# Second routing of a graph-network kernel: node update, row statistics and TensorE's transposes go pair by pair, on raw rows

### Which function is being tuned?

```python
def _layernorm(x, axis=-1, eps=1e-05):
    m = jnp.mean(x, axis=axis, keepdims=True)
    v = jnp.var(x, axis=axis, keepdims=True)
    return (x - m) / jnp.sqrt(v + eps)
...
    # end of the second graph layer
    z = _gcn_conv(z, edge_index, W2, b2, n)
    z = jnp.where(z >= 0, z, prelu_a[None, :] * z)
...
    # second mixture, h = _layernorm(x)
    logits = x @ gate_w + gate_b
    probs = jax.nn.softmax(logits, axis=-1)
    idx = jnp.argmax(probs, axis=-1)
    prb = jnp.take_along_axis(probs, idx[:, None], axis=1)[:, 0]
    one_hot = jax.nn.one_hot(idx, E, dtype=jnp.float32)
    pos = (jnp.cumsum(one_hot, axis=0) * one_hot).sum(-1).astype(jnp.int32) - 1
    kept = pos < C
...
    x = x + _L1_gnn_ref(_layernorm(x, axis=-1), edge_index, ...)
    x = x + _L1_ffn_ref(_layernorm(x, axis=-1)[None], ...)[0]
```

### Which lines change?

The update goes by pairs of tiles: scale and bias (`linear`), PReLU's two halves (`bend`), and the add that completes the pair. `linear` runs one pair ahead, and the statistics of a pair (`measure`) are taken one pair behind. As soon as a pair is complete, TensorE transposes its raw rows and multiplies them by the gate matrix; all raw products stay in PSUM. The column sums of the gate matrix are computed by TensorE with a matrix of ones. Mean and deviation are then applied to the logits of all tiles at once: (raw - mean x column sum) x rstd + bias. The pass that made normalized rows for the projection is gone; the pass that stages normalized rows for the scatter stays. The loops are unrolled. The store and the weight loads are issued when the last pair is complete.

```diff
--- before.py
+++ after.py
@@ -894,8 +894,6 @@
 assert DUMP + NB * P <= SLOTS
 XS = 4
 WIDE = D + 4
-ZT = 10
-assert TL % ZT == 0
 CT = 5
 GT = 2 * CT
 GP = CT
@@ -1976,13 +1974,19 @@
         bias = cx.sb("bias", [P, E])
         gbias = cx.sb("gbias", [P, D])
         slope = cx.sb("slope", [P, D])
-        zn = cx.sb("zn", [P, ZT * D])
-        s_zx = cx.sem("zx")
-        project = Project(nc, cx, E, m.ident, w)
+        zn = [cx.sb(f"zn{p}", [P, 2, D]) for p in range(2)]
+        xT = [cx.sb(f"xT{p}", [P, 4 * P]) for p in range(2)]
+        sums = cx.sb("sums", [P, E])
+        ps_t = [cx.pb(f"ps_t{p}", [P, 4 * P]) for p in range(2)]
+        ps_raw = cx.pb("ps_raw", [P, TL, E])
+        ps_sums = cx.pb("ps_sums", [P, E])
+        s_lin, s_bend = cx.sem("lin"), cx.sem("bend")
+        s_new, s_turn, s_xT, s_raw = cx.sem("new"), cx.sem("turn"), cx.sem("xT"), cx.sem("raw")
+        PAIRS = TL // 2
         xs = [cx.sb(f"xs{s}", [P, WIDE]) for s in range(XS)]
         extra = cx.sb("extra", [P, TL, 4])
         idx = [cx.sb(f"idx{s}", [P, 1], I32) for s in range(XS)]
-        s_w, s_x, s_keep = cx.sem("w"), cx.sem("x"), cx.sem("keep")
+        s_w, s_keep = cx.sem("w"), cx.sem("keep")
         s_ahead = cx.sem("ahead")
         s_var, s_sd, s_z, s_ez = cx.sem("var"), cx.sem("sd"), cx.sem("z"), cx.sem("ez")
         s_both, s_prefix = cx.sem("both"), cx.sem("prefix")
@@ -1997,7 +2001,7 @@
             sp.dma_start(bias[:], row_of(a["gate_b"])).then_inc(s_w, 16)
             sp.dma_start(gbias[:], row_of(a["gb2"])).then_inc(s_w, 16)
             sp.dma_start(slope[:], row_of(a["slope"])).then_inc(s_w, 16)
-            sp.wait_ge(s_x, 1)
+            sp.wait_ge(s_new, PAIRS)
             kept = m.x[:].rearrange("p (t d) -> p t d", d=D)
             sp.dma_start(a["out"][0:(NB - 1) * P, :].rearrange("(t p) d -> p t d", p=P), kept[:, 0:NB - 1, :]).then_inc(s_keep, 16)
             sp.dma_start(a["out"][(NB - 1) * P:N, :], kept[0:LAST, NB - 1, :]).then_inc(s_keep, 16)
@@ -2013,14 +2017,39 @@
         @block.tensor
         def _(pe):
             pe.wait_ge(s_w, 64)
-            project.tensor(pe)
+
+            def turn(i):
+                pe.wait_ge(s_new, i + 1)
+                wait(pe, s_xT, i - 1)
+                for k in range(4):
+                    at = (i * 4 + k) * P
+                    ins = nc.tensor.transpose(ps_t[i % 2][:, k * P:(k + 1) * P], m.x[:, at:at + P], m.ident[:])
+                ins.then_inc(s_turn, 1)
+
+            def product(i):
+                pe.wait_ge(s_xT, i + 1)
+                for k in range(4):
+                    ins = nc.tensor.matmul(ps_raw[:, i * 2 + k // DC, :], xT[i % 2][:, k * P:(k + 1) * P], w[:, k % DC, :],
+                                           start=k % DC == 0, stop=k % DC == DC - 1)
+                ins.then_inc(s_raw, 1)
+
+            for c in range(DC):
+                ins = nc.tensor.matmul(ps_sums[:], m.ones_f[:], w[:, c, :], start=c == 0, stop=c == DC - 1)
+            turn(0)
+            for i in range(1, PAIRS):
+                turn(i)
+                product(i - 1)
+            product(PAIRS - 1)
             rank_tensor(nc, pe, m, r, 1, s_both, s_prefix)
 
         @block.scalar
         def _(act):
+            for i in range(PAIRS):
+                act.wait_ge(s_turn, i + 1)
+                wait(act, s_raw, i - 1)
+                nc.scalar.activation(xT[i % 2][:], ps_t[i % 2][:], ACT.Copy).then_inc(s_xT, 1)
             act.wait_ge(s_var, 1)
             nc.scalar.activation(cx.sd[:], cx.var[:], ACT.Sqrt).then_inc(s_sd, 1)
-            project.scalar(act)
             act.wait_ge(s_z, 1)
             nc.scalar.activation(r.prob[:], r.logits[:], ACT.Exp).then_inc(s_ez, 1)
 
@@ -2029,39 +2058,52 @@
             v = nc.vector
             ch = Chain(dve, s_ch)
             dve.wait_ge(s_w, 64)
-            with dve.Fori(0, TL // ZT) as i:
-                ch.at(i, 2)
-                for j in range(ZT):
-                    t = i * ZT + j
-                    acc = m.acc[:, bass.ds(t * D, D)]
-                    ins = v.scalar_tensor_tensor(acc, acc, m.dis[:, bass.ds(t, 1)], gbias[:], ALU.mult, ALU.add)
-                ch.link(ins)
-
-                acc, xt = m.acc[:, bass.ds(i * (ZT * D), ZT * D)], m.x[:, bass.ds(i * (ZT * D), ZT * D)]
-                v.scalar_tensor_tensor(xt, acc, 0.0, xt, ALU.max, ALU.add)
-                for j in range(ZT):
-                    ins = v.scalar_tensor_tensor(zn[:, j * D:(j + 1) * D], m.acc[:, bass.ds((i * ZT + j) * D, D)], 0.0,
-                                                 slope[:], ALU.min, ALU.mult)
-                ch.link(ins)
-                v.tensor_tensor(xt, xt, zn[:], ALU.add).then_inc(s_zx, 1)
-                dve.wait_ge(s_zx, i + 1)
-            ch.end(TL // ZT)
-            dve.sem_inc(s_x, 1)
-            row_stats(nc, dve, ch, cx, m.x, s_var, s_sd, 0)
-
-            def make(pair, p):
-                for j in range(2):
-                    t = pair * 2 + j
-                    ins = v.tensor_scalar(project.row[p][:, j, :], m.x[:, bass.ds(t * D, D)], cx.mean[:, bass.ds(t, 1)],
-                                          cx.rstd[:, bass.ds(t, 1)], ALU.subtract, ALU.mult)
+
+            def two(buffer, i):
+                return buffer[:, i * 2 * D:(i * 2 + 2) * D]
+
+            def linear(i):
+                for t in (i * 2, i * 2 + 1):
+                    acc = m.acc[:, t * D:(t + 1) * D]
+                    ins = v.scalar_tensor_tensor(acc, acc, m.dis[:, t:t + 1], gbias[:], ALU.mult, ALU.add)
+                ins.then_inc(s_lin, 1)
+
+            def bend(i):
+                dve.wait_ge(s_lin, i + 1)
+                v.scalar_tensor_tensor(two(m.x, i), two(m.acc, i), 0.0, two(m.x, i), ALU.max, ALU.add)
+                v.scalar_tensor_tensor(zn[i % 2][:], two(m.acc, i).rearrange("p (t d) -> p t d", d=D), 0.0,
+                                       slope[:].unsqueeze(1).to_broadcast([P, 2, D]), ALU.min, ALU.mult).then_inc(s_bend, 1)
+
+            def measure(i):
+                dve.wait_ge(s_new, i + 1)
+                for t in (i * 2, i * 2 + 1):
+                    ins = tile_stats(nc, cx, m.x, t)
                 return ins
 
-            def post(pair, p):
-                return v.tensor_tensor(r.logits[:, bass.ds(pair * 2, 2), :], project.ps_h[p][:],
-                                       bias[:].unsqueeze(1).to_broadcast([P, 2, E]), ALU.add)
-
-            project.vector(dve, ch, make, post, 0)
-            dve.wait_ge(project.s_post, TL // 2)
+            linear(0)
+            for i in range(PAIRS):
+                if i + 1 < PAIRS:
+                    linear(i + 1)
+                bend(i)
+                if i:
+                    measure(i - 1)
+                dve.wait_ge(s_bend, i + 1)
+                v.tensor_tensor(two(m.x, i), two(m.x, i), zn[i % 2][:].rearrange("p t d -> p (t d)"), ALU.add).then_inc(s_new, 1)
+            ch.at(0, 1)
+            ch.link(measure(PAIRS - 1))
+            ch.end(1)
+            finish_stats(nc, dve, ch, cx, s_var, s_sd, 0)
+            dve.wait_ge(s_raw, PAIRS)
+
+            over = lambda ap: ap.unsqueeze(2).to_broadcast([P, TL, E])
+            by_expert = lambda ap: ap.unsqueeze(1).to_broadcast([P, TL, E])
+            ch.at(0, 5)
+            ch.link(v.tensor_copy(sums[:], ps_sums[:]))
+            ch.link(v.tensor_tensor(r.tmp[:], over(cx.mean[:]), by_expert(sums[:]), ALU.mult))
+            ch.link(v.tensor_tensor(r.logits[:], ps_raw[:], r.tmp[:], ALU.subtract))
+            ch.link(v.tensor_tensor(r.logits[:], r.logits[:], over(cx.rstd[:]), ALU.mult))
+            ch.link(v.tensor_tensor(r.logits[:], r.logits[:], by_expert(bias[:]), ALU.add))
+            ch.end(1)
             route(nc, dve, ch, m, r, 1, CAPACITY, MT1, m.out1, s_z, s_ez, s_both, s_prefix)
             ch.at(0, 4)
             ch.step(v.tensor_copy(extra[:, :, 0], m.out1.weight[0][:]))
```

### What did one profiled run look like?

One profiled execution on the slowest core, in us unless ns is written; L12 is line 12 of the kernel. 1 busy time (PEld: TensorE's weight loads), 2 busy tenths in 40 slices (PEclk: granted clock), 3 DMA queues, 4 the chain that ended last, 5 costly groups with the idle time before them and its releaser, 6 DMA issues. The chain is left out here.

```text
span 6291.9 us, 107871 instructions
## 1 busy us (share of the span) xinstructions
PE 4862.5 (77%) x22727; PEld 3369.1 (54%) x22728; DVE 3144.1 (50%) x9155; ACT 1669.8 (27%) x3820; POOL 4153.9 (66%) x4332
## 2 busy tenths in 40 slices
PE   5688978888888709999937777877678778844699
PEld 3454337777777608999933333333233333313698
DVE  7687765555555521111155555555455555565354
ACT  0004745555555305555500000000100000001454
POOL 5777767777777567777766777777577777731211
PEclk7767989999999659999966666666566666655899
DMA  6100014433345522111153333333533333334210
GB/s 201 42 1 1 1 42 108 107 107 107 108 107 100 143 82 69 36 38 38 34 166 95 105 105 105 105 105 105 117 105 105 105 105 105 105 54 144 76 34 26
DMA packets 304704, 541.08 MB, mean 86 GB/s; under 512 B 99147, under 2 KB 203817, under 8 KB 303952
## 3 DMA queue, kind: packets, MB, share of 16 engines
q0 software_dynamic: 186448, 395.78, 23.9%
q1 hardware_dynamic: 102880, 130.25, 6.3%
q10 hardware_dynamic: 15264, 13.90, 0.6%
HBM read 443.44 MB, written 97.91 MB: 86 GB/s over the span
## 5 line engine op out<-in xcount | busy, mean ns | idle before, releaser
L851 PE MATMUL conv_ps_o<-all_big 128*128 128x256 f32 x3520 | 1779.6, 617 | 487.7 <-DMA all_big<-table,all_big 235.3
L523 POOL DMA_INDIRECT all_big<-table,all_big x1760 | 1667.0, 947 | 614.9 <-issue 535.5
L851 PEld LDWEIGHTS conv_ps_o<-all_big 128*128 128x128 f32 x3520 | 797.2, 278 | 1469.7 <-DVE all_big L862 1095.8
L871 DVE TENSOR_TENSOR all_big<-all_big,conv_ps_o 128x256 f32 x1760 | 741.1, 421 | 1091.8 <-PE conv_ps_o L851 1000.9
L538 POOL DMA_INDIRECT all_big<-table,all_big x928 | 889.1, 958 | 311.0 <-issue 254.1
L197 POOL DMA_INDIRECT list_b<-first_place_b x831 | 807.7, 972 | 320.1 <-issue 261.1
L197 POOL DMA_INDIRECT list_a<-all_big x491 | 490.7, 999 | 200.2 <-issue 154.4
L670 ACT ACTIVATE all_big<-all_big 128x128 f32<-128x128 bf16 x928 | 493.9, 602 | 322.2 <-PE att_ps_o L624 322.1
L862 DVE TENSOR_SCALAR all_big<-all_lane_row,all_big 128x128 f32<-128x128 f32 x1760 | 524.4, 298 | 15.0 <-issue 14.8
L624 PE MATMUL att_ps_o<-all_big 128*128 128x257 f32 x1856 | 487.7, 409 | 32.5 <-DVE all_big L785 32.2
L785 DVE SCALAR_TENSOR_TENSOR all_big<-all_big,att_ps_o 128x257 f32 x464 | 224.3, 483 | 379.2 <-ACT all_big L686 138.9
(11 more groups left out here) (336 smaller groups left out, 6189.3 us busy)
## 6 DMA issues: line engine op xcount, KB each, us to landing
all_big<-table,all_big POOLq DMA_INDIRECT x2688, 2.8
slots<-pre_blank SPq DMA_DIRECT2D x1, 13568.0 KB
ea_x<-slots SPq DMA_DIRECT2D x106, 128.0 KB
results<-ea_y ACTq DMA_DIRECT2D x106, 128.0 KB
list_b<-first_place_b POOLq DMA_INDIRECT x831, 2.1
table<-all_big SPq DMA_DIRECT2D x50, 256.0 KB
all_big<-in_e0w SPq DMA_DIRECT2D x1, 8192.0 KB, 40.4
all_big<-in_e0w SPq DMA_DIRECT2D x2, 4096.0 KB, 34.5
```

The lines of the kernel that those rows point to most:

```text
L523: pool.indirect_dma_start(out=rows[s][:, j, :], out_offset=None, in_=table, in_offset=bass.IndirectOffsetOnAxis(ap=records[:, u * G + j, 0 ...
L851: ins = nc.tensor.matmul(ps_o[p][:], onehot[p][:, j, :], rows[s][:, j, :], start=j == 0, stop=j == G - 1)
L871: v.tensor_tensor(acc, acc, ps_o[s % 2][:], ALU.add).then_inc(s_acc, 1)
```

### How fast was the old version?

| what | value |
|---|---|
| median of 3 runs | 6302.11 us (6298.29 to 6302.15) |
| profiled execution, its own time | 6293.63 us |
| span of the profile | 6291.9 us |
| busy over the span: PE, DVE, ACT, POOL | 77%, 50%, 27%, 66% |
| TensorE clock granted, mean over the span | 0.775 |

### What was predicted before the run?

In the second routing VectorE bounds the update and TensorE the projection after it; overlapped, VectorE's 3.3 us a pair bounds. Softmax 64 us sooner, less 4 us for transfers meeting the scatter, net about 60 us: 6242 us, likely 6231 to 6258.

### What happened to the run time?

The edit saved 0.96% of the run time.

| kernel | median us | lowest to highest | ratio to before, 95% interval |
|---|---|---|---|
| before | 6300.89 (4 runs) | 6298.29 to 6302.15 | 1 |
| after | 6237.01 (4 runs) | 6236.43 to 6238.91 | 0.9904 (0.9892 to 0.9916) |

The new kernel is faster by 63.9 us between the medians; the ratio stands for 60.5 us, its interval for 53 to 68 us. First the head of the page of the new kernel: the span, and each engine's busy us, share of the span and instructions. TensorE is as busy as before (4861.5 us; 4862.5 before) in a span that is 54.7 us shorter.

What follows compares the result with a forecast made beforehand.

Steps and rivals of the forecast that it cites:

- the overlap: Second routing: TensorE's projection, 2.44 us a pair, goes under VectorE's own work of 3.3 us a pair; softmax 64 us sooner.
- Two readings behind the forecast: VectorE's pair cost: 0.65 us for one PReLU operation; first routing's 34 us for 24.5 pairs, 1.39 us each.
- The price of the collision: Second routing's scatter: store and weight loads start 13 us later, scatter 64 us sooner, so they overlap; 4 us taken off.
- The slower outcome: VectorE's pairwise update: gaps of 0.65 us open at four links of each pair, 65 us, about 6307 us; slower 0.02.

### Why was the prediction right?

The forecast was 6242 us, 60 us less than the kernel before, by four steps: TensorE's projection disappears under VectorE's update; a pair then costs VectorE 3.3 us; the softmax so starts 64 us sooner; and 4 us are lost because the scatter meets the transfers. The measured time was 6237.01 us against 6300.89 us, a ratio of 0.9904 (0.9892 to 0.9916). The gain lies in the second routing, from its first update to the experts' first instruction on VectorE: this stage took 253.31 us before and 194.66 us in the new kernel.

**The main cause is the overlap, and it was named rightly.** Before, the update and the statistics ran on VectorE alone, and the projection then ran at TensorE's pace: 246 instructions in a window of 50 us, busy throughout, 62.9 us from the first normalized rows to the softmax. By the profile, in the new kernel VectorE was busy for 80.77 of the 80.81 us of the pairwise update, TensorE for 62.26 us inside the same time. When the only change to the new kernel was that TensorE waited for the last pair, the stage went from 194.7 to 244.5 us and the gain over the kernel before shrank to 9.9 us. That one wait is worth 49.9 us of the stage: 58.4 us later at the softmax, less 8.4 us that the scatter then won back.

**The rest is the pairwise update.** Put into the kernel before alone, with the old projection behind it, it took 7.1 us off the stage and 9.5 us off the time. Both halves without the overlap, the raw rows and the pairwise update, gave 8.8 us in the stage; the raw form is there because a row's mean and deviation are not known when TensorE takes it. Whether normalized rows, made pair by pair, could have been overlapped as well was not tried.

**The sizes.** A pair cost VectorE 3.25 us where 3.3 had been estimated, and all pairs 80.8 us where 83 had; from the last add to the softmax it was 7.1 us where 8 had. Together the softmax came 67.4 us sooner instead of 64. The operations on 512 columns were sized as a fifth of those on 2560, 0.57 us; they start 0.60 us apart. Two readings behind the forecast were a little off without changing the sum: a fifth of 3.44 us, for the second half of the PReLU, is 0.69 and not 0.65, and the first routing's 49 starts span 24 pairs, 1.42 us each, and not 24.5. The Trainium skill, page "VectorE: DVE Perf Modes", section "The TRN2 errata — SBUF-src ops pay a fixed extra latency per instruction", says that each instruction pays a fixed time beside its elements, and gives 0.691 us for one float32 add of 512. The trace agrees with the duration of one such add (0.67 to 0.69 us); in a row the operations overlap by their records, and 0.60 us from start to start is the cost.

**The price of the collision was the term that was too small.** The scatter needed 69.2 us from first to last start instead of 60.7: 8.55 us where 4 had been taken off, a figure that had not been worked out from any row. In its first 26 us it issued 14 scatters at a DMA share of 0.96, where the kernel before issued 21 at 0.29. Sending the store of the finished rows out in five parts during the update, with every buffer where it was, brought the scatter to 63.3 us and the stage down by 6.0 us. So 6.0 of the 8.55 us are due to the store that now ran late. When TensorE was made to wait for the last pair, the store and the weight loads were over before the scatter began, its buffers lay in the same places, and it took 60.8 us: so nearly all of the 8.55 us came from these transfers. The 2.5 us that the store leaves are then the weight loads', by subtraction; the loads alone were not moved. The Trainium skill, page "DMA: Bandwidth & Descriptors", section "Queues, rings and completion order", says that each DMA engine takes turns between the queues that have work, a packet at a time. The trace agrees in that the scatters were slowed, a third fewer in the same time, and not stopped.

**The slower outcome did not come, and its price was a misreading.** It would have needed an idle time of 0.65 us at each of the four places in a pair where an operation needs the result of another, 65 us in all. The kernel before shows gaps of that size only where its update loop turns (0.68 us at 5617.17) or ends (0.61 us at 5672.74). Inside a turn the operation that needs the scale and bias began 0.17 us behind it, and the add, which needs the PReLU's second half, 0.03 us (5624.13 + 3.44 to 5627.60). At 0.17 us the four places would cost 17 us, not 65. In the new kernel no operation of a pair shows idle time. Mostly an operation of another pair stands between an operation and the one that needs its result, but not everywhere: nothing stands between the first pair's PReLU and its add, or between the last pair's add and its statistics, and these began 0.04 us after what they waited for (5609.75 to 5609.79, 5687.68 to 5687.72). So at these two kinds of link no gap of 0.65 us was there to be hidden.

That the sum came out so near is in part luck: the softmax came 3.4 us sooner than forecast and the scatter and what follows it gave back 4.7 us more, so the two errors nearly cancelled, 67.4 - 8.7 = 58.7 us in the stage against the forecast's 60. The difference of the medians, 63.9 us, is a little more than that; timed again beside the kernel before, the same new kernel gained 55.8 us (0.9910, 0.9894 to 0.9927), so what exceeds the stage is most likely spread between executions.

### What carries over to other kernels?

When one engine's pass only waits for another engine's pass to end, look for an algebraic form in which its input does not need the late quantity. Here the mean and deviation moved from the rows to 8 logits a row. The form saves almost nothing by itself (1.7 us in the stage), and the overlap that it permits saved 50. The gain is at most the shorter of the two engines' times, so compare their pace first: 2.44 us a pair of tiles for TensorE against 3.25 for VectorE. Then ask what now starts at the same time: the shortened path met a store that could have left earlier, and that cost 6 of the 8.55 us by which the scatter grew.

### What did the runs show of the hardware that had not been expected?

TensorE's granted clock stayed at 0.50, the level of 1.2 GHz, through the whole stage in both forms: with the engine busy for 50.00 of 50.00 us by the profile before, and for 62.26 of 80.81 us after. So the looser pace of the new form cost no clock, and a full busy column was no sign of the higher one.
